# Sum of rows and normalized rows: from one VectorE operation to six scaled ScalarE operations at the end of ScalarE's list

**Profile.** How to read it: one execution, slowest core, us unless ns; L and a number is a source line. 1 busy time by engine, 2 the same in 40 slices (tenths; PEclk the granted TensorE clock), 3 DMA queues, 4 the chain that set the end, 5 groups by cost and what they waited for, 6 DMA issues and landing times. The chain is left out here.

```text
span 1879.1 us, 35459 instructions
## 1 busy us (share of the span) xinstructions
PE 1584.3 (84%) x9358; PEld 1156.3 (62%) x9358; DVE 1483.3 (79%) x5940; ACT 1103.3 (59%) x1869; POOL 1216.9 (65%) x1130
## 2 busy tenths in 40 slices
PE   1756999999999999999999999999999925566550
PEld 1534777777777777777777777777777713444430
DVE  2436999999999999999999999999999835444440
ACT  2744777777777777777777777777777411111100
POOL 0103777777777777777777777767777774666665
PEclk9888999999999999999999999999999968766675
DMA  7797766676666666666656666666663005444432
GB/s 142 123 158 144 141 130 135 125 126 121 119 115 108 110 111 108 109 104 106 106 103 111 106 105 106 107 107 99 111 108 75 16 15 115 78 78 78 78 49 26
DMA packets 274229, 193.24 MB, mean 103 GB/s; under 512 B 65513, under 2 KB 255652, under 8 KB 273992
## 3 DMA queue, kind: packets, MB, share of 16 engines
q1 hardware_dynamic: 222600, 174.32, 52.1%
q0 software_dynamic: 51200, 17.87, 7.6%
q10 hardware_dynamic: 320, 0.00, 0.0%
HBM read 84.83 MB, written 83.73 MB: 90 GB/s over the span
## 5 line engine op out<-in xcount | busy, mean ns | idle before, releaser
L567 POOL DMA_INDIRECT slot_rows<-xs,slot x768 | 823.6, 1072 | 219.5 <-issue 211.4
L560 POOL TENSOR_TENSOR rs<-ve,neg_half 128x6 f32<-128x6 f32 x128 | 172.0, 1344 | 290.8 <-DVE ve L1208 290.8
L626 ACT ACTIVATE img<-img 84x980 f32<-84x980 f32 (+1 forms) x192 | 341.7, 1781 | 18.8 <-DMA img<-in_x 14.4
L826 PE MATMUL bank<-img,w_tok 126*128 126x392 f32 (+1 forms) x640 | 223.9, 497 | 24.0 <-DMA img<-img 24.0
L608 POOL DMA_INDIRECT out_rows<-img,etok x128 | 199.2, 1556 | 39.3 <-issue 36.7
L826 PEld LDWEIGHTS bank<-img,w_tok 126*128 126x128 f32 (+1 forms) x640 | 117.9, 192 | 96.8 <-issue 26.4
L662 ACT ACTIVATE xs<-h,nb,rs 128x128 f32<-128x128 f32 x384 | 154.7, 482 | 34.7 <-DVE nb L1268 34.7
L907 PE MATMUL bank<-a_t,v 128*128 128x325 f32 (+2 forms) x768 | 167.0, 353 | 1.1 <-DVE a_t L1262 1.1
L889 PE MATMUL bank<-pos_a,v 128*128 128x325 f32 (+2 forms) x768 | 167.6, 353 | 0.0
L678 ACT ACTIVATE xh<-h,nb,rs 128x128 f32<-128x128 f32 x384 | 154.0, 482 | 3.5 <-DVE nb L1268 3.5
L1089 PE MATMUL bank<-img 128*128 128x128 f32 x256 | 57.9, 398 | 111.5 <-DVE etok L1567 111.5
(11 more groups left out here) (191 smaller groups left out, 3659.1 us busy)
## 6 DMA issues: line engine op xcount, KB each, us to landing
img<-in_x SPq DMA_DIRECT2D x384, 150.1 KB
img<-img SPq DMA_DIRECT2D x256, 160.8 KB
img<-img SPq DMA_DIRECT2D x128, 128.6 KB
out_rows<-fin SPq DMA_DIRECT2D x128, 128.0 KB
slot_rows<-xs,slot POOLq DMA_INDIRECT x768
slot_rows<-init_rows SPq DMA_DIRECT2D x16, 540.0 KB, 11.5
img<-slot_rows SPq DMA_DIRECT2D x32, 270.0 KB, 3.0
h<-in_txt SPq DMA_DIRECT2D x64, 128.0 KB, 2.6
```

The lines of the kernel that those rows point to most:

```text
L560: g.tensor_tensor(out=rs[:, q.u], in0=ve[:, q.u], in1=neg_half[:, :], op=ALU.pow).then_inc(s_rs, 1)
L567: g.indirect_dma_start(out=slots_d, out_offset=bass.IndirectOffsetOnAxis(ap=slot[0:nt, q.x, r, part:part + 1], axis=0), in_=xs[0:nt, q.x, ...
L626: a.activation(cols[:, b0:b0 + nb, :], raw[:, q.u, :].rearrange("p (t b) -> p b t", b=P)[:, b0:b0 + nb, :], ACT.Copy)\
L826: ins = mm(bank[:, 4, 0:2 * PATCHES], w_tok[r, m, :], xk[r, k.u, :, m, :], start=(m == 0), stop=(m == SHIFT - 1))
```

**Timings so far.**

- median of three executions: 1882.81 us (1880.6 to 1882.98)
- the profiled execution: 1880.86 us, span 1879.1 us
- TensorE matmuls busy: 1584.3 us, 84%
- VectorE busy: 1483.3 us, 79%
- ScalarE busy: 1103.3 us, 59%
- GpSimd busy: 1216.9 us, 65%

**Computes.**

```python
def _layernorm(x, axis=-1, eps=1e-05):
    m = jnp.mean(x, axis=axis, keepdims=True)
    v = jnp.var(x, axis=axis, keepdims=True)
    return (x - m) / jnp.sqrt(v + eps)
...
def _L0_attn_ref(x, ...):        # x is the normalized h
    key_phase = jnp.tanh(x @ Wk + bk) * pi
    query_phase = jnp.tanh(x @ Wq + bq) * pi
    V = (x @ Wv + bv)
    ...                          # causal sums over four sets and over positions
    gate = jax.nn.sigmoid(x @ Wg + bg)
    total = gate * total + (1.0 - gate) * pos_contrib
    return x + total / norm @ Wo + bo
...
h = _L0_tok_ref(x, W, b, token, pos)
h = jnp.concatenate([h, txt], axis=1)
h = h + _L0_attn_ref(_layernorm(h), ...)
h = h + _L0_ffn_ref(_layernorm(h), ...)   # 64 experts, top 2, and a shared one
```

**Modification.**

`hbo` is written by ScalarE as h * (rs + 1) + nb, which equals h + (h * rs + nb), in six operations. They stand behind `gate(k)`, at the end of ScalarE's list, ahead of `image_rows` of the next turn. VectorE makes rs + 1 for the six tiles. The addition of the output bias moves from turn k to the next turn. Waits that named `v_hb` name `a_hb`.

```diff
@@ ScalarE, image_rows(k), and SyncE, text(q)
-                wait(act, S["v_hb"], k, 2)
+                wait(act, S["a_hb"], k, 2)
...
@@ ScalarE, normal_1(k)
                 wait(act, S["pe_tx"], k, 1)
-                wait(act, S["v_hb"], k, 1)
...
+            def residual(k):
+
+                act.wait_ge(S["v_rp"], k.count())
+                act.wait_ge(S["a_h"], k.count())
+                wait(act, S["v_h2"], k, 2)
+                for i in range(2 * NT):
+                    ins = a.activation(hbo[:, k.u, i, :], h[:, k.u, i // NT, i % NT, :], ACT.Identity,
+                                       bias=nb1[:, k.u, i:i + 1], scale=rp1[:, k.u, i:i + 1])
+                ins.then_inc(S["a_hb"], 1)
...
@@ ScalarE, body(k)
                 if k.runs():
                     waves(k)
                     gate(k)
+                    residual(k)
...
@@ VectorE
-            def residual(k):
-
-                dve.wait_ge(S["a_xh"], k.count())
-                wait(dve, S["v_h2"], k, 2)
-                TT(hbo[:, k.u], h[:, k.u].rearrange("p s t d -> p (s t) d"), xh[:, :, :], ALU.add).then_inc(S["v_hb"], 1)
+            def residual_scale(k):
+
+                wait(dve, S["p_rs1"], k)
+                wait(dve, S["a_hb"], k, 2)
+                TS(rp1[:, k.u, :], rs1[:, k.u, :], 1.0, None, ALU.add).then_inc(S["v_rp"], 1)
...
             def residual_bias(k):
 
-                dve.wait_ge(S["v_hb"], k.count())
+                dve.wait_ge(S["a_hb"], k.count())
...
@@ VectorE, body(k)
                     bias_scale(k, ms1, rs1, nb1, S["p_rs1"], S["v_nb1"])
+                    residual_scale(k)
...
                     mix(y)
-                if k.runs():
-                    residual(k)
                 if w.runs():
                     slots(w)
                 if z.runs():
                     shared_product(z)
-                if k.runs():
-                    residual_bias(k)
+                if y.runs():
+                    residual_bias(y)
```

More of the change, by code:

```diff
@@ L296, in program @@
         nb1 = sb("nb1", [128, 2, 2 * NT])
+        rp1 = sb("rp1", [128, 2, 2 * NT])
         hbo = sb("hbo", [128, 2, 2 * NT, D])
@@ L403, in program @@
         names = """pe_tok pe_th pe_tx pe_k pe_q pe_v pe_g pe_sc pe_pf pe_pa pe_ta1 pe_ta pe_tx2 pe_f1 pe_lgt pe_f3 pe_lg pe_wo pe_o
-            v_ht v_bnt v_st1 v_mm1 v_dd1 v_vs1 v_ve1 v_nb1 v_qn v_v v_ma v_mb v_w v_u v_tot v_hb v_hbo v_h2 v_st2 v_mm2 v_dd2
+            v_ht v_bnt v_st1 v_mm1 v_dd1 v_vs1 v_ve1 v_nb1 v_qn v_v v_ma v_mb v_w v_u v_tot v_rp v_hbo v_h2 v_st2 v_mm2 v_dd2
             v_vs2 v_ve2 v_nb2 v_su v_max v_lohi v_imax v_idx v_hot v_both v_cnt v_pick v_place v_over v_slot v_fin
             v_rlo v_sgl v_sg v_ssum v_sinv v_meta
-            a_d0 a_d1 a_d2 a_h a_xh a_xt a_thk a_thq a_abs a_sin a_g a_x2 a_x2t a_lgt a_sl a_lg a_small
+            a_d0 a_d1 a_d2 a_h a_hb a_xh a_xt a_thk a_thq a_abs a_sin a_g a_x2 a_x2t a_lgt a_sl a_lg a_small
             p_rs1 p_rs2 p_go""".split()
@@ L473, in text @@
                 wait(sp, S["a_xh"], q, 2)
-                wait(sp, S["v_hb"], q, 2)
+                wait(sp, S["a_hb"], q, 2)
                 wait(sp, S["v_bnt"], q, 2)
```

**Outcome.** New time over old: 1.0657, so slower.

The changed kernel takes 2003.63 us (median, 2000.32 to 2008.97) against 1880.79 us of the kernel before on the same chip: 122.8 us more, ratio 1.0657, 95% interval 1.0643 to 1.067. The profiled execution has a span of 2004.8 us.

What follows compares the result with a forecast made beforehand. TensorE was taken as the bound of the stage of pairs, busy 1207.10 of 1220 us. A stall of 2.3 us in 61 turns, 140 us, on 1882.8 us gave 2023 us, slower, range 1985 to 2042 us.

Steps and rivals of the forecast that it cites:

- TensorE is the bound, with no slack to give the stall back: Stage of the pairs: TensorE busy 1207.10 of 1220 us at granted clock 1.00, so it can't give the stall back.
- The idle time ahead of the gate can't take them: ScalarE's list: 1.80 us idle before the gate, but the six operations go between gate and copy of the image rows.
- The size of the operations: ScalarE: six operations shaped like those writing the normalized rows, 2.41 us a turn.
- Its mean load allows that: ScalarE, busy 912.44 us in the stage of 1220 us, has room by the sum for the six operations.
- 2.3 us a turn: Stall per turn from the late copy: late scores, plus late statistics and masks that TensorE's attention products need.
- 2.1 us: TensorE's scores, which began 0.37 us after the copy's end, start about 2.1 us later.
- one turn of 21.75 us: Length of a turn in the kernel before, taken as 923.70 - 901.95 us.
- 61 turns: About 61 turns run in the steady form, each with the stall: 61 x 2.3 = 140 us.
- VectorE's saved 0.8 us is off the path: VectorE's saving lies behind the stall; if its list paced the turn, 49 us saved, 1834 us (faster by over 0.2%: 0.04).

**Why the prediction came out right in sign and range, with a stall sized too large.**

**Main cause.** The six operations, 2.40 us, stand in ScalarE's list between the gate and the copy of the next pair's image rows out of PSUM bank 7. TensorE's scores write into that bank and wait for the copy. TensorE stands idle ahead of them for 1.91 us a turn on the mean, 2.05 us in the turn shown, and TensorE is the engine that paces the turn. The mean turn behind the first three goes from 21.97 to 23.88 us, and 120.9 of the 125.7 us by which the span grew lie between the first scores and the last. With the same six operations put ahead of the gate, and nothing else changed, the kernel was 18.7 us slower than the one before and not 122.8 us. With the statistics read straight from PSUM, so that only the scores still waited for the late copy, the ratio was 1.0639, against 1.0657.

**"TensorE is the bound, with no slack to give the stall back": right.** Its busy time in the stage stayed the same (1207.10 and 1205.37 us), while the stage went from 1220 to about 1330 us.

**"The idle time ahead of the gate can't take them": right.** The gate waits for TensorE's product whatever ScalarE does; in the changed kernel ScalarE is idle for 1.74 us ahead of the gate and pays 2.40 us behind it. With three operations ahead and three behind, the turn was 0.77 us longer, with all six behind 1.91 us, and with all six ahead 0.20 us. So nearly all the cost comes from the operations behind the gate; those ahead of it cost only what is too long for the idle time. The Trainium skill, "Trainium Architecture — The Big Picture", section "Inside one NeuronCore", says that each engine has its own instruction stream and that the engines meet only through semaphores. By that rule the time in which an engine waits at one entry of its list can't be used by work that stands behind that entry, and the trace agrees with its 1.74 us that stayed idle.

**The size of the operations: right.** Six took 2.40 us where 2.41 us was taken from the operations that write the normalized rows. The Trainium skill, "ScalarE: Activation LUTs", section "What ACT_TABLE_LOAD costs", puts an ACTIVATE with immediate scale and bias at 186 ns + 0.833 ns per element, about 93 ns more for each operand of one value per partition, and lets neighbours overlap by about 93 ns. An estimate from that page for 128 elements and two such operands is 479 ns, or 386 ns from start to start. The trace has a mean of 481 ns, and three operations hold the copy back by 1.15 us, 383 ns each.

**"Its mean load allows that": right, but it answers less than it seems.** In the next turn, with four buffers for the rows, all six operations cost 0.17% (0.07 to 0.27). In the next turn with the two buffers that the kernel has, they cost 12%: the load of the next text rows had to wait until they had read the buffer, and VectorE stood idle for 3.8 us a turn; about 37 of the 227.5 us went with turns in which TensorE had a granted clock of 0.88 to 0.94.

**"2.3 us a turn": the step that was too large.** I took 2.1 us for the scores and went up to 2.3 us, because the masks follow the late statistics in VectorE's list and TensorE's products need the masks. The 2.1 us were right: the scores came 5.09 us after the gate's products and before 3.02 us, a delay of 2.07 us. The addition was smaller than 0.2 us against the kernel before: from the scores to the products that use the masks it took 3.43 us, before 3.38 us. With the statistics read from PSUM the turn at full clock was 0.22 us shorter than in the changed kernel, 23.66 us against 23.88 us, so the late statistics count for little, but not surely for nothing.

The larger part of the error is in the turn that I started from. I took one turn of 21.75 us for all, and measured from such a turn the growth is 23.88 - 21.75 = 2.13 us. But the kernel before has a mean turn of 21.97 us, as some of its turns are up to 22.9 us long. In one of 22.40 us TensorE waited 0.42 us for another tile, the image rows ahead of their transposition. The changed kernel has such waits too, and there they run out while the copy is late anyway: in a turn with 0.36 us of this wait the scores waited only 1.48 us, and the turn was 23.88 us like the others. So the mean turn grew by 1.91 us.

**"61 turns": nearly right.** From the first scores to the last there are 63 steps, and over them the growth is 1.92 us each, the three slow ones at the start included. That gives 121 us where the sum had 61 x 2.3 = 140 us. The forecast of 2023 us was 19 us too high.

**"VectorE's saved 0.8 us is off the path": right in the main.** With the old kernel's VectorE list kept and six more ScalarE operations added behind the gate, the kernel was 133.2 us slower, 10 us more than the change, and not the 49 us more that 0.8 us in each of 61 turns would make. At full clock the two turns differ by 0.05 us, 3 us in all, and four more turns at a lower granted clock, about 1.35 us each, make most of the rest. The two kernels were measured on two chips. And with the six operations in the next turn and four buffers, where no stall hides it, VectorE's relief made the kernel no faster (ratio 1.0017).

**What to carry to other kernels.**

Before work moves to an engine with free time, find where in its list the idle time lies and what it waits for: work placed behind the wait pays nearly in full, work placed ahead of it is nearly free as long as it fits into the idle time. Then look at the instruction that comes right after the new work and at who waits for it, and at the buffers that the new work reads: whatever refills them now waits for it too. Two waits of the same length at the same moment can have one cause while one of them makes nearly all of the cost; take one away to see which. When two kernels have the same time, compare their turns as well as their totals, and look at the granted clock of each turn.

**What the runs showed that I had not expected.**

The readers of `h`, moved by about 7 us within a turn of 22 us, made the kernel 12% slower through a load of 128 KB, issued 64 times in the whole kernel, once a turn. The moment of its issue, not its size, set VectorE's wait of 3.85 us: with four buffers in place of two the load of the same size was issued ahead of the six operations, and the time went from 1.12 to 1.0017 of the kernel before.

The stall also made the turns regular. Behind the first three, the kernel before has turns between 21.73 and 22.94 us, its last one aside, and the changed one has 23.88 or 23.89 us in all but four of 60.

TensorE's clock was granted at the lower level more often in kernels that let TensorE wait longer. Of the 60 turns behind the first three, the kernel before, with waits of at most 1.0 us, had one such turn, its last. With a wait of about 2 us in nearly every turn it was 2 turns in the changed kernel and 6 in each of two others (the old kernel with six more operations, and the changed one with statistics from PSUM). It was 30 turns where TensorE waited 2.3 us a turn behind the late load of the text rows. One such turn is shown in full: behind a wait of 2.06 us six matmuls ran at 1.2 GHz and took 2.51 us in place of 1.35 us. The last turn aside, these turns were 1.2 to 1.7 us longer, on the mean of each kernel, than those at full clock. The waits aren't the whole of it, as kernels with the same wait of 2.05 us differ, and why they differ isn't shown.
